# Two transformer layers on one core: the feed-forwards as one pipeline over four batches

### Which function is being tuned?

```python
x = layernorm(x + attn0(x))          # latent attention, 16 heads, causal
x = layernorm(x + ffn0(x))           # the two feed-forwards are where the change acts
x = layernorm(x + attn1(x))          # differential attention, 8 pairs of heads, causal
x = layernorm(x + ffn1(x))

def ffn0(x):                         # wu, wg, wd: ternary weights, 1024 hidden units
    hidden = silu(x @ wu.T) * (x @ wg.T)
    return hidden @ wd.T

def ffn1(x):                         # ternary weights in groups of 64
    h = silu(x @ gate.T) * (x @ up.T)
    hn = h * rsqrt(mean(h * h, -1) + eps)
    return hn @ proj.T

def layernorm(x):                    # no weights, eps 1e-5
    m, v = mean(x, -1), var(x, -1)
    return (x - m) / sqrt(v + 1e-5)
```

### What does the change do?

The hardware loop over batches goes away, and the work of neighbouring batches is interleaved. The two pairs of PSUM banks 0 to 3 become one ring that chunks, transposes and (in layer 1) sums of squares use in the order of `ring_of`. The down matmuls of a chunk come some chunks behind its up and gate matmuls, four tiles at once in banks 4 to 7 (`DOWN_AT`); half of a batch's down chunks fall into the next batch. `fxh` and `fxl` are doubled, `fxn` and `fxp` are gone: ScalarE normalises in place in `y`, with a scale and a bias that GpSimd works out in two more small operations. The statistics, norm, transposes and split of batch 0 are issued inside the last slots of the attention. The additions of layer 0 are one instruction of four tiles. In layer 1 the squares of odd chunks are summed by GpSimd and those of even ones by VectorE, and TensorE adds both. The preparation of layer 1's first weights (`first_weights1`) is spread over the chunks of layer 0's last batch. Tiles of SBUF are placed anew where lifetimes now overlap. Removed bodies are cut below.

```diff
-        fxh = sb("ff", "fxh", [P, NC, S], F16)
-        fxn = sb("ff", "fxn", [P, TB, D], F32)
-        fxp = sb("ff", "fxp", [P, TB, D], F32)
+        fxh = sb("ff", "fxh", [P, 2, NC, S], F16)
...
+        def ring_of(rms):
+            order = [("pre", 0)]
+            for b in range(B):
+                for e in range(NE):
+                    if e == 2 and rms and b:
+                        order.append(("squares", b - 1))
+                    if e == 4 and b + 1 < B:
+                        order.append(("pre", b + 1))
+                    order.append(("chunk", b * NE + e))
+                if not rms and b:
+                    order.append(("post", b - 1))
+            order.append(("squares" if rms else "post", B - 1))
+            return order, {x: k for k, x in enumerate(order)}
+        DOWN_AT = {4: (0,), 5: (1,), 6: (2,), 7: (3,), 0: (4, 5), 1: (6,), 2: (7,)}
         def rstd_of(pool, f, w, b):
             pool.wait_ge(f.stats[w], b + 1)
             nc.gpsimd.tensor_tensor(rvar[:, w], bnmv[:, w, :, 1], epsc[:, 0:1].broadcast_to([P, TB]), ALU.add).then_inc(f.rstep[w], 1)
...
+            nc.gpsimd.tensor_tensor(nmean[:, w], bnmv[:, w, :, 0], minus[:], ALU.mult)
+            pool.wait_ge(f.rstep[w], 2 * b + 1)
+            nc.gpsimd.tensor_tensor(rstd[:, w], rvar[:, w], mhalf[:, 0:TB], ALU.pow).then_inc(f.rstep[w], 1)
+            pool.wait_ge(f.rstep[w], 2 * b + 2)
+            nc.gpsimd.tensor_tensor(nmean[:, w], nmean[:, w], rstd[:, w], ALU.mult).then_inc(f.rs[w], 1)
+        def stats(dve, f, w, b):
+            if w == POST:
+                dve.wait_ge(f.add, b + 1)
+            nc.vector.memset(carrier[:], 0.0)
+            for i in range(TB):
+                nc.vector.bn_stats(bnst[:, w, i], y[:, b * TB + i, :]).then_inc(f.sstep[w], 1)
+            dve.wait_ge(f.sstep[w], b * TB + TB)
+            nc.vector.memset(carrier[:], 0.0)
+            for i in range(TB):
+                last = nc.vector.bn_aggr(bnmv[:, w, i], bnst[:, w, i])
+            last.then_inc(f.stats[w], 1)
+        def normalize(act, f, w, b):
+            act.wait_ge(f.rs[w], b + 1)
+            for i in range(TB):
+                t = y[:, b * TB + i, :]
+                last = nc.scalar.activation(t, t, ACT.Identity, scale=rstd[:, w, i:i + 1], bias=nmean[:, w, i:i + 1])
+            last.then_inc(f.norm[w], 1)
+        def x_high(act, f, place, b):
+            act.wait_ge(f.xt[PRE], b + 1)
+            if b >= 2:
+                act.wait_ge(f.ug, NE * (b - 1))
+            at = 2 * (place[("pre", b)] % 2)
+            nc.scalar.activation(fxh[:, b % 2], ps[:, at:at + 2, :], ACT.Copy).then_inc(f.xh[PRE], 1)
+        def x_low(dve, f, place, b):
+            dve.wait_ge(f.xh[PRE], b + 1)
+            at = 2 * (place[("pre", b)] % 2)
+            nc.vector.tensor_tensor(fxl[:, b % 2], ps[:, at:at + 2, :], fxh[:, b % 2], ALU.subtract).then_inc(f.xl[PRE], 1)
+        def transposed(pe, f, w, b, at):
+            pe.wait_ge(f.norm[w], b + 1)
+            for c in range(NC):
+                for i in range(TB):
+                    last = nc.tensor.transpose(ps[:, at + c, bass.ts(i, P)], y[:, b * TB + i, bass.ts(c, P)], ident[:])
+            last.then_inc(f.xt[w], 1)
         def ffn_pool(pool, f, rms):
-            def batch(b, before, behind):
-                if before:
-                    rstd_of(pool, f, POST, b - 1)
+            def inverse_rms(b):
+                pool.wait_ge(f.rms, 3 * b + 1)
+                nc.gpsimd.tensor_tensor(frms[:], frms[:], epsc[:, 1:2].broadcast_to([P, TB]), ALU.add).then_inc(f.rms, 1)
+                pool.wait_ge(f.rms, 3 * b + 2)
+                nc.gpsimd.tensor_tensor(frms[:], frms[:], mhalf[:, 0:TB], ALU.pow).then_inc(f.rms, 1)
+            def add_squares(n):
+                b, e = divmod(n, NE)
+                pool.wait_ge(f.sq, n + 1)
+                if e >= 5:
+                    pool.wait_ge(f.ssq, 3 * b + (e - 3) // 2)
+                nc.gpsimd.tensor_tensor(fssq[:, b % 2, 1], fssq[:, b % 2, 1], fsq[:, 1], ALU.add).then_inc(f.ssq, 1)
...
+            order, place = ring_of(rms)
+            def banks(x):
+                k = place[x]
+                if k >= 2:
+                    kind, n = order[k - 2]
+                    if kind == "chunk":
+                        pe.wait_ge(f.h, n + 1)
+                    elif kind == "squares":
+                        pe.wait_ge(f.rms, 3 * n + 1)
+                    else:
+                        pe.wait_ge(f.xl[PRE if kind == "pre" else POST], n + 1)
+                return 2 * (k % 2)
+            def transposes(w, b):
+                transposed(pe, f, w, b, banks(("pre" if w == PRE else "post", b)))
+            def up_gate(n):
+                b, e = divmod(n, NE)
+                at = banks(("chunk", n))
+                if e == 0:
+                    pe.wait_ge(f.xl[PRE], b + 1)
+                for m in range(2):
+                    for c in range(NC):
+                        w = wug[:, c, m, bass.ts(e, P)]
+                        mm(ps[:, at + m], w, fxh[:, b % 2, c], c == 0, False)
+                        last = mm(ps[:, at + m], w, fxl[:, b % 2, c], False, c == NC - 1)
+                last.then_inc(f.ug, 1)
+            def down(b, e):
+                if e == 0 and b:
+                    pe.wait_ge(f.add, b)
+                pe.wait_ge(f.hl, b * NE + e + 1)
+                for i in range(TB):
+                    o = ps[:, 4 + i, 0:D]
+                    mm(o, fhh[:, e, bass.ts(i, P)], wdn[:, e], e == 0, False)
+                    last = mm(o, fhl[:, e, bass.ts(i, P)], wdn[:, e], False, e == NE - 1)
+                last.then_inc(f.down, 1)
+            def squares(b):
+                at = banks(("squares", b))
+                pe.wait_ge(f.ssq, b * 3 + 3)
+                pe.wait_ge(f.ssqv, b * 3 + 3)
+                for k in range(TB):
+                    for half in range(2):
+                        last = mm(ps[:, at, 2 * k:2 * k + 2], fssq[:, b % 2, half, bass.ts(k, P)], ones[:, 0:2], half == 0, half == 1)
+                last.then_inc(f.ssmm, 1)
+            for b in range(B):
                 for e in range(NE):
...
+                    if ("squares", b - 1) in place and e == 2:
+                        squares(b - 1)
+                    if ("pre", b + 1) in place and e == 4:
+                        transposes(PRE, b + 1)
+                    up_gate(b * NE + e)
+                    for d in DOWN_AT.get(e, ()):
+                        if e >= 4 or b:
+                            down(b if e >= 4 else b - 1, d)
+                if ("post", b - 1) in place:
+                    transposes(POST, b - 1)
+            for d in range(4, NE):
+                down(B - 1, d)
+            if rms:
+                squares(B - 1)
+            else:
+                transposes(POST, B - 1)
...
+            for b in range(B):
                 for e in range(NE):
-                    bank = 2 * (e % 2)
-                    act.wait_ge(f.ug, b * NE + e + 1)
-                    act.wait_ge(f.t, b * NE + max(e - 1, 0))
-                    nc.scalar.activation(fsig[:, e % 2], ps[:, bank], ACT.Sigmoid,
+                    n = b * NE + e
+                    if ("squares", b - 1) in place and e == 2:
+                        mean_square(b - 1)
+                    if ("pre", b + 1) in place and e == 4:
+                        x_high(act, f, place, b + 1)
+                    if b >= 2 and e == 0 and not rms:
+                        xt_high(b - 2)
+                    act.wait_ge(f.ug, n + 1)
+                    if n >= 2:
+                        act.wait_ge(f.t, n - 1)
+                    at = 2 * (place[("chunk", n)] % 2)
+                    nc.scalar.activation(fsig[:, e % 2], ps[:, at], ACT.Sigmoid,
                                          scale=1.0 if rms else ffscale[:, 0:1]).then_inc(f.sig, 1)
...
+                    if n:
+                        high(n - 1)
+                    if b + 1 < B and e == 2:
+                        normalize(act, f, PRE, b + 1)
+                    if b and e == 6:
+                        normalize(act, f, POST, b - 1)
+                    if b == B - 1 and not rms:
+                        early(e)
+            high(B * NE - 1)
+            if rms:
+                mean_square(B - 1)
+                normalize(act, f, POST, B - 1)
+            else:
+                xt_high(B - 2)
+                early(NE)
+                normalize(act, f, POST, B - 1)
                 xt_high(B - 1)
...
+            def add(b):
+                dve.wait_ge(f.down, NE * b + NE)
+                t = y[:, bass.ts(b, TB), :]
+                if rms:
+                    dve.wait_ge(f.rms, 3 * b + 3)
+                    for i in range(TB):
+                        last = nc.vector.scalar_tensor_tensor(t[:, i], ps[:, 4 + i, 0:D], frms[:, i:i + 1], t[:, i], ALU.mult, ALU.add)
                 else:
...
```

(216 more changed lines are left out.)

124 lines of the change are left out of this document (53 added, 71 removed).

### What does the profiler show before the change?

How to read it: one execution, slowest core, us unless ns; L and a number is a source line. 1 busy time by engine, 2 the same in 40 slices (tenths; PEclk the granted TensorE clock), 3 DMA queues, 4 the chain that set the end, 5 groups by cost and what they waited for, 6 DMA issues and landing times.

```text
span 1493.4 us, 28753 instructions
## 1 busy us (share of the span) xinstructions
PE 1305.6 (87%) x10122; PEld 1084.2 (73%) x10122; DVE 1038.6 (70%) x2002; ACT 859.4 (58%) x2293; POOL 724.0 (48%) x852
## 2 busy tenths in 40 slices
PE   5458998999999978785999999999999999968775
PEld 4347887887888864444888888888888888854444
DVE  2536666666666765765688877887878788756776
ACT  6246666665666634333576666676766666744443
POOL 0176776776787603444344444444444444333343
PEclk9679999999999988997999999999999999998998
DMA  7110210210101010001000100020000000000000
GB/s 263 46 50 16 65 44 16 65 43 16 23 16 43 16 50 30 1 0 46 1 1 2 68 1 1 1 68 2 1 2 1 22 2 1 1 1 1 15 14 29
DMA packets 14264, 40.47 MB, mean 27 GB/s; under 512 B 2992, under 2 KB 7600, under 8 KB 12976
## 3 DMA queue, kind: packets, MB, share of 16 engines
q1 hardware_dynamic: 14128, 38.69, 8.4%
HBM read 28.20 MB, written 2.10 MB: 20 GB/s over the span
## 4 chain that ended last, share of the span: by engine, by line
PE 73%; DVE 9%; issue 8%; POOL 6%; ACT 3%; DMA 1%; DVEq 0%; POOLq 0%; SPq 0%; ACTq 0%
PE ps L860 62%; PE ps L952 5%; POOL fhl L467 3%; PE ps L1061 2%; PE ps L1086 2%; PE ps L972 1%; DVE ft L643 1%; DVE bnst L598 1%; POOL rstd L454 1%; DVE y L670 1%; DVE fhf L648 1%; DMA lraw<-in_wlora 1%; DVE fxn L614 0%; DVE p L1572 0%; PE ps L488 0%
## 5 line engine op out<-in xcount | busy, mean ns | idle before, releaser
L1429 DVE TENSOR_TENSOR pTl<-ps,pTh 128x1024 f16<-128x1024 f32 (+3 forms) x128 | 105.4, 823 | 127.5 <-ACT pTh L1193 127.4
L780 POOL TENSOR_TENSOR swp<-swp,sinq 64x1024 f32<-64x1024 f32 x31 | 75.5, 2435 | 136.2 <-DMA swp<-qf 136.0
L860 PE MATMUL ps<-fxh,wug 128*128 128x512 f16 x256 | 104.3, 407 | 42.0 <-DVE fhf L648 36.6
L1175 ACT ACTIVATE E<-ps,negm 128x512 f32<-128x512 f32 (+3 forms) x256 | 132.5, 528 | 3.0 <-DVE negm L1423 3.0
L1250 ACT ACTIVATE E<-ps,negm 128x128 f32<-128x128 f32 (+3 forms) x256 | 132.9, 532 | 0.0
L467 POOL TENSOR_TENSOR fhl<-fhf,fhh 128x512 fp32r<-128x512 f32 x64 | 82.8, 1294 | 97.0 <-ACT fhh L556 97.0
L1193 ACT ACTIVATE pTh<-ps 128x1024 f16<-128x1024 f32 (+3 forms) x128 | 90.2, 704 | 63.7 <-PE ps L952 60.8
L1423 DVE TENSOR_REDUCE negm<-ps 128x2 f32<-128x1024 f32 (+3 forms) x128 | 104.8, 819 | 29.7 <-PE ps L860 27.0
L860 PE MATMUL ps<-mask,identb 128*128 128x128 bf16 x512 | 118.1, 231 | 0.0
L1558 DVE TENSOR_REDUCE negm<-ps 128x2 f32<-128x256 f32 (+3 forms) x128 | 104.8, 818 | 15.2 <-PE ps L860 14.9
L860 PE MATMUL ps<-kTh,qh 128*128 128x256 f32 (+2 forms) x256 | 103.3, 403 | 8.5 <-ACT qf L1185 7.2
(11 more groups left out here) (249 smaller groups left out, 5114.0 us busy)
## 6 DMA issues: line engine op xcount, KB each, us to landing
swp<-qf SPq DMA_DIRECT2D x64, 128.0 KB, 2.3
wraw<-in_ffn SPq DMA_DIRECT2D x8, 768.0 KB, 4.6
raw<-in_w1qkv SPq DMA_DIRECT2D x4, 1024.0 KB, 4.9
rawabs<-in_ffn_abs SPq DMA_DIRECT2D x3, 1024.0 KB, 13.8
xraw<-in_xT SPq DMA_DIRECT2D x1, 2048.0 KB, 7.6
rawqn<-in_w0qn SPq DMA_DIRECT2D x4, 512.0 KB, 3.8
rawo<-in_w0o SPq DMA_DIRECT2D x4, 512.0 KB, 4.8
y<-in_x SPq DMA_DIRECT2D x1, 2048.0 KB, 12.1
```

The costliest lines, as they stand in the source:

```text
L780: nc.gpsimd.tensor_tensor(swp[64:128, w], swp[64:128, w], sinq[64:128, :].unsqueeze(1).broadcast_to([64, 2, S]), ALU.mult).then_inc(s_rope ...
L860: return nc.tensor.matmul(o, l, rr, start=start, stop=stop)
L1175: last = nc.scalar.activation(E0[:, n % 2, j, 0:kw(i)], o[:, 0:kw(i)], ACT.Exp, bias=negm[:, n % 4, j:j + 1], accum_out=lsum[:, n % 8, j:j ...
L1429: nc.vector.tensor_tensor(pTl0[:, n % 3, :, 0:width], o[:, :, 0:width], pTh0[:, n % 3, :, 0:width], ALU.subtract).then_inc(a0.tpl, 1)
```

### What were the times without the change?

| What | Value |
|---|---|
| time, median of 3 runs (lowest, highest) | 1494.46 us (1493.42, 1501.04) |
| the profiled execution: its own time, its span | 1495.22 us, 1493.4 us |
| mean granted TensorE clock | 0.957 of full speed |
| busy in the span: PE, DVE, ACT, POOL | 87%, 70%, 58%, 48% |
| layer 0 feed-forward, 598 to 640 us: PE, DVE, ACT, POOL busy of 42 us | 33.44, 30.59, 17.96, 20.47 us |
| layer 1 feed-forward, 1385 to 1430 us: PE, DVE, ACT, POOL busy of 45 us | 31.23, 35.23, 20.04, 18.13 us |
| PE waiting, all of the program: matmuls for `fhf` of VectorE (L648) | 36.6 us in 30 waits |
| transposes of one batch on PE (8, L488), in the chain of waits | 1.98 us |

### What did the forecast say?

The order of the work, not a full engine, was taken to bound the feed-forward. About 22 us saved in layer 0 and 23 us in layer 1 make 45: 1494.5 - 45 = 1449 us, range 1434 to 1466 us.

### Did it help?

Change in run time: -4.0%.

The changed kernel takes 1436.98 us (median; 1434.99 to 1443.18), the kernel before 1499.59 us in the same comparison (1493.42 to 1503.62). The ratio is 0.9596, with a 95% interval of 0.9561 to 0.9630. The profiled executions have spans of 1441.4 us and 1493.4 us: the trace of after is one of its longer runs and the trace of before its shortest, so the two traces differ by 52 us where the medians differ by 63.

A forecast was written before the change was run, and what follows sets the result against it.

The forecast's parts named there:

- 10 + 7 + 6 us for layer 0: Layer 0's feed-forward: about 10 us saved over 4 batches, 7 at the entry, 6 at the exit; about 22 us booked.
- 20 + 7 - 4 us for layer 1: Layer 1's feed-forward: 20 us saved over its batches, 7 for the entry, end 4 us longer; about 23 us saved.
- the one that was argued: Feed-forward: with down matmuls between the chunks, TensorE should be nearly fed instead of waiting for VectorE's product.
- The pace of a batch: Feed-forward batches: layer 0 from 32.1 to 29 to 30 us, layer 1 from 35.6 to about 30.5 us.
- 2 us for stalls: Layer 0's batches: about 2 us each added for statistics and bank handovers that hold up VectorE.
- The entry: Start of each feed-forward: goes into the attention's tail and gives back about 7 us a layer.
- The exit of layer 0: 690.2 to 704.9 us in the kernel before: loses the weight preparation in it, 6 us.
- The end of layer 1: Gets 4 us longer, because the last sum of squares and its root now follow the last down matmul.
- VectorE was not the limit: Layer 0's feed-forward: VectorE's work, about 23 us a batch, loses 3.3 us of norm writing and fits below TensorE's 27.2.
- The feared stalls: Chunks wait for transposes' splits, ScalarE and VectorE lists stall behind norms, attention's tail stretches: about 1505 us; slower had chance 0.02.

### Why was the prediction right, and which terms were off?

**The outcome and its main cause.** The change takes the kernel from 1499.6 to 1437.0 us, 0.9596 of the time (0.9561 to 0.9630). The forecast was 1449 us in a range of 1434 to 1466, from 1494.5 us before. So 45 us were booked and 63 were saved (57 by the two traces, without the start that differs between executions): inside the range, near its lower end. The booked terms are 10 + 7 + 6 us for layer 0 and 20 + 7 - 4 us for layer 1, 46 us; the forecast rounds the 23 of layer 0 to 22. The main cause is the one that was argued: with the down matmuls of one chunk behind the up and gate matmuls of another, TensorE has work while ScalarE and VectorE turn its last result into h. Waits of TensorE inside the two feed-forwards fell from 83 to 30 us, and a middle batch from 33 or 34 to 26.6 us in layer 0 and from 36 or 37 to 29.1 us in layer 1. With only the order of the down matmuls undone (seven chunks in one block), all else kept, the kernel took 1460.7 us, 24 us more. It is the largest part that a run shows by itself. With the last chunk's down matmuls also moved two chunks forward the kernel took 1487.9 us.

**The pace of a batch: mis-sized.** The prediction worked out 27.2 us of TensorE work for a batch of layer 0 (15.4 for the up and gate matmuls, 7.8 for the down matmuls, 4.0 for two sets of transposes) and added 2 us for stalls. For layer 1 it put 30.5 us a batch without a sum of that kind. So it booked 10 us for the batches of layer 0 and 20 us for those of layer 1. From the first up matmul to the last down matmul the traces show 127.0 against 107.4 us and 141.6 against 115.6 us, so 19.6 and 26.0 us.

The work was priced too high, by two rows that were read from outside a dense stream. The transposes were taken at 1.98 us a set, from the entry, where the granted clock was 0.50 (557.5 to 559.5 us). In the middle of a batch the kernel before already had them at 1.04 us, at a granted clock of 1.00 (lines of its timeline):

```profile
557.54 1.97 PE L488 MATMUL ps<-ident,fxn 128*128 128x128 f32 x8 [5.44 <-DVE fxn L614]
584.16 1.04 PE L488 MATMUL ps<-ident,fxn 128*128 128x128 f32 x8
```

And 1.92 us for a chunk's eight up and gate matmuls runs to the end of the last one, which overlaps what follows. From start to start they are 0.216 us apart in both kernels, so eight take 1.73 us. In the kernel after, eight up and gate matmuls with eight down matmuls behind them take 2.69 us (first up matmul of three chunks, lines of the timeline from 598.7 to 625.6 us):

```profile
601.63 0.39 PE L913 MATMUL ps<-fxh,wug 128*128 128x512 f16 x1
...
604.32 0.39 PE L913 MATMUL ps<-fxh,wug 128*128 128x512 f16 x1
...
607.01 0.39 PE L913 MATMUL ps<-fxh,wug 128*128 128x512 f16 x1
```

Eight chunks are 21.5 us, and the two sets of transposes in the same batch took 1.03 and 1.06 us: 23.6 us, where 27.2 was booked. The batch from 598.8 to 625.4 us had TensorE busy for 23.9 of 26.6 us and waiting for 2.7 (0.77 and 0.87 us for VectorE's product, 1.01 for the norm). So the stalls were 2.7 us, somewhat more than the 2 that were added, and the work was 3.3 us less.

The sum also left out the clock. Over the two middle batches of layer 0 the granted clock was 0.95 and 0.90 before, and 1.00 in a batch after, and the same 144 matmuls or so had TensorE busy for 26.7 to 27.1 us before and 23.9 after, by these rows of the windows of the kernel before and the kernel after:

```profile
597.00:631.00 34.00, 26.72 (x147) 15.54 (x145) 23.51 (x52) 13.05 (x20) 15.36 (x15) 0.95 0.00 1
631.00:665.00 34.00, 27.14 (x144) 15.83 (x144) 22.61 (x51) 12.66 (x20) 14.56 (x14) 0.90 0.00 0
```

```profile
598.80:625.40 26.60, 23.94 (x145) 15.92 (x146) 17.90 (x40) 15.53 (x27) 13.05 (x17) 1.00 0.00 1
```

The clock has two levels, 1.2 and 2.4 GHz, and the means lie between. The Trainium skill ("TensorE: Matmul & The Clock Gate", section "HAM oscillation — how this bites in real kernels") describes a kernel in which TensorE's waits for DMA between groups of matmuls send the clock back to the lower level, so that each group starts slow. The traces agree in the main, with waits for other engines in the place of DMA: in the run with the last chunk's down matmuls moved forward, eight up and gate matmuls behind a wait took 3.43 us at 0.54 instead of 1.92 us. But the short waits that are left do not settle the level: behind waits of 1.01 and 0.87 us the kernel after ran on at 1.00 from 598.8 us and at 0.86 from 625.4 us, and in layer 1 its batches have 0.95 and 0.93.

**The entry: right by the trace.** Booked were 7 us a layer, for issuing batch 0's norm, transposes and split inside the attention's tail. Between the traces it is 6.7 and 6.1 us. Taken out of the tail again they cost 8.5 and 8.1 us by the trace, and 19 us in all by the medians (1456.4 us), so the entry is the second cause.

**The exit of layer 0: nearly the right size, the wrong reason.** Booked were 6 us, for the preparation of layer 1's weights that leaves the chain of waits; measured were 4.3 us. But with the preparation back in one block the kernel took 1437.9 us, no more than the 1437.0 of the change, and its exit was 1.3 us longer, not 6. Before, the block stood in the chain ahead of the last norm, which VectorE wrote behind it. Now ScalarE writes that norm, and VectorE's part of a block runs beside it. That is read from the chains; no run undid both together.

**The end of layer 1: nearly right.** The last sums of squares and their root follow the last down matmul. Booked were 4 us more; it is 14.3 against 8.8 us, 5.5 more.

**Who writes the norm.** With the norm back on VectorE, in place, the kernel took 1441.9 us, 5 us more, which is within the noise of the two medians; a batch of layer 0 took 27.1 us in place of 26.6. VectorE was not the limit, as the prediction said (17.9 us busy of 26.6). ScalarE pays 587 ns for 128x256 where VectorE mostly takes 405. The Trainium skill ("ScalarE: Activation LUTs", section "What ACT_TABLE_LOAD costs") gives 280 ns + 0.833 ns an element with a bias per partition, and 93 ns for one operand of that kind more; by that, an estimate of 586 ns with scale and bias, and the trace agrees.

**The feared stalls.** The way to a slower kernel was that chunks wait for transposes and norms by 8 us a batch beyond the sum. They did not come: all of TensorE's waits in a steady batch of layer 0 are 2.7 us.

**What stays open.** The undone parts (order of the down matmuls, entry, norm, weight preparation) add up to 24 + 19 + 5 + 1 = 49 of the 63 us, of which only the first two stand clear of noise. The other 14 to 20 us were not tested singly. Untested among the rest are the ring, the four banks for the sums and the squares split between two engines. The trace points to the handovers at a batch's edge: waits for the additions (L670 before) fell from 13.9 to 1.2 us with four banks for the sums in place of two. Parts may also count twice or hide one another, so 49 is no exact share. The loop written out on the kernel before changed nothing (1498.07 against 1498.19 us).

### What carries over to other kernels?

Where a group of matmuls needs a result that went through two other engines, put independent matmuls of an earlier chunk between, across the edge of the batch too, and then check every in-order list for where the producer of the last chunk stands: eight matmuls a batch in a place that waited for GpSimd cost 27 us here. Price a matmul stream from start to start inside a dense stretch, with the granted clock of that stretch beside it, not by the length of one group to its end or by rows behind a wait. A block of side work matters only if its engine's list has something behind it that the chain needs; here, with that one thing on another engine, spreading the block brought nothing (1437.9 against 1437.0 us).

### What was not expected of the hardware?

A wait of 2.6 us of TensorE at each edge between batches cost more than itself. With the eighth chunk's down matmuls behind the next batch's chunk 0 in place of chunk 2, and the other seven in one block in both kernels, there were 15.6 us of waits for GpSimd, all waits of TensorE together rose by 13.5 us (141.8 to 155.3), and the kernel took 27 us more. The granted clock of a batch of layer 1 there was 0.86, and 0.89 with the eighth at chunk 2 (1362 to 1393 us); in the changed kernel it was 0.93 and 0.95:

```profile
1383.60:1420.80 37.20, 30.19 (x154) 17.83 (x153) 19.84 (x45) 17.95 (x35) 18.41 (x21) 0.86 0.04 15
```

```profile
1325.40:1354.50 29.10, 25.97 (x153) 17.22 (x153) 18.34 (x35) 16.44 (x31) 16.88 (x18) 0.95 0.00 1
1354.50:1383.60 29.10, 25.99 (x152) 17.77 (x152) 19.62 (x45) 17.86 (x34) 17.96 (x21) 0.93 0.06 19
```

VectorE adds four tiles of 256 from four PSUM banks in one instruction in 1275 ns, where four instructions of one tile took 476 ns each, 1904 together.
